# Attention rebuilt around halves of a batch: row-tiled products of four at once, one stretch over the full array, one visit to the column tiles

### What is the reference?

```python
x = x + tanh(g_xattn[0]) * xattn0(layernorm(x), ctx)     # layer 0 of the attention
x = x + tanh(g_ffn[0]) * moe(layernorm(x))
x = x + tanh(g_xattn[1]) * xattn1(layernorm(x), ctx)     # layer 1 of the attention
x = x + tanh(g_ffn[1]) * linear(layernorm(x))
# xattn: q, k, v = x @ Wq + bq, ctx @ Wk + bk, ctx @ Wv + bv, in 16 heads of 8
#        softmax(q @ k.T / sqrt(8)) @ v, then @ Wo + bo
```

### What does the change do?

The stacked rows are laid out in another order, so that a head has 32 rows of its own at one of four places, and QS and KS (not masked, two buffers each) hold it. A product of a head is then a matmul over those 32 rows alone: row tile g, and column block c for the head 4g+c. The masks and QM go away, and with them the wait `q_masked`. A step is now two halves h, each for two groups: `max_and_scores` interleaves the eight max matmuls of the next two groups with the eight score matmuls of these two, four different row tiles and four different banks in turn; then the subtractions of both groups (`subtract_max`); then everything else over the full array in one stretch (first half: v projection, transposes for batch B+3, output projection of batch B-2, q and k projection; second half: both stacks of batch B+2); then one visit to the column tiles for two groups (`weighted`). The weighted sums have bank 6 alone, transposes bank 4, v bank 5, and 7 the projections of q, k and the output. Transposes run one batch further ahead, the output projection and the residual one batch later, and the parts of a tile are loaded four tiles ahead.

```diff
-            def max_pass(p, g, B):
-
-                if g == 0:
-                    wait(pe, q_masked, B + 1)
-                    wait(pe, q_masked3, B + 1)
-                    wait(pe, k_stacked, B + 1)
-                wait(pe, max_got, B * 4 + (g - 1))
-                for j in range(J):
-                    mm = pe.matmul(bank[g % 2][:, j * P:(j + 1) * P], QM[:, p, g, j, :], KS[:, p, g, :],
-                                   start=True, stop=True)
...
+            def max_matmul(p, g, c):
+
+                u = slice(32 * g, 32 * g + 32)
+                return pe.matmul(bank[g % 2][:, c * P:(c + 1) * P], QS[u, p, c, :], KS[u, p, c, :],
+                                 start=True, stop=True)
+
+            def score_matmul(p, g, c):
+
+                u = slice(32 * g, 32 * g + 32)
+                return pe.matmul(bank[2 + g % 2][:, c * P:(c + 1) * P], KS[u, p, c, :], QS[u, p, c, :],
+                                 start=(c == 0), stop=False, skip_group_check=True)
...
+            def max_and_scores(pm, hm, p, h, B):
+
+                wait(pe, max_got, B * 4 + (2 * h + 2))
+                wait(pe, exp_done, B * 4 + 2 * h)
+                for c in range(J):
+                    for u in range(2):
+                        mm = max_matmul(pm, 2 * hm + u, c)
+                        if c == J - 1:
+                            mm.then_inc(max_mm, 1)
+                    for u in range(2):
+                        score_matmul(p, 2 * h + u, c)
...
+                        subtract_max(p, h, B)
+                        if h == 0:
...
+                                v_project(layer, q, B + 1)
...
+                                wait(pe, q_stacked, B + 2)
+                                transposes(layer, i + 1 + p, q, B + 3)
+                            if not end:
+                                wait(pe, split_done, B + 2)
+                            if b is None or b >= 2:
+                                o_project(layer, p, B - 2)
+                            if b is None or b + 2 < NB:
+                                qk_project(layer, p, B + 2)
...
+                                stacks(B + 2)
...
+                        if h == 1:
+                            weighted(p, 0, B)
+                        elif b != 0:
+                            weighted(q, 1, B - 1)
...
+                    maxima(2, B)
+                    if layer == 1 and ahead:
+                        tile_add(i + 2, p, n)
+                        before_tile_statistics(n)
+                    maxima(3, B)
...
+                        low_parts(layer, B + 2)
...
+                    if b != 0:
+                        turn_context(q, B - 1)
...
+                        residual(layer, i - 1, p, B - 2)
+                        before_statistics(layer, B - 2)
+                    if not end:
+                        maxima(0, B + 1)
...
+                    elif layer == 1 and ahead:
+                        normalised(layer, i + 2, p, B + 4)
```

544 lines of the change are left out of this document (258 added, 286 removed).

### What did one profiled run look like?

The page is one execution under the profiler, slowest core; times in us unless marked ns, Lnnn a source line. Parts: engine busy times, 40 slices in busy tenths (PEclk is TensorE's granted clock), DMA queues, the critical chain, the costliest instruction groups (busy, mean ns, idle before and its releaser), DMA issues.

```text
span 443.7 us, 10955 instructions
## 1 busy us (share of the span) xinstructions
PE 338.7 (76%) x3728; PEld 244.1 (55%) x3728; DVE 308.2 (69%) x898; ACT 202.5 (46%) x433; POOL 127.3 (29%) x149
## 2 busy tenths in 40 slices
PE   2888999999996558221775787348888888889995
PEld 1766777777764333220774663336655556556664
DVE  4698988989889884300233043366898888989895
ACT  1475867767743742000220111015666566556650
POOL 6020000000101117775043647143342243241021
PEclk9999999999996859865786859656999999999998
DMA  7954435342003032333000101332213112210003
GB/s 227 300 174 148 129 137 177 107 159 89 2 0 97 1 108 83 97 104 95 1 26 24 49 24 53 112 108 82 75 54 106 56 53 81 78 53 6 0 1 97
DMA packets 34620, 37.41 MB, mean 84 GB/s; under 512 B 3297, under 2 KB 28578, under 8 KB 34594
## 3 DMA queue, kind: packets, MB, share of 16 engines
q1 hardware_dynamic: 31074, 29.96, 21.1%
q0 software_dynamic: 2560, 6.30, 4.7%
q10 hardware_dynamic: 960, 0.82, 0.7%
HBM read 23.43 MB, written 13.63 MB: 84 GB/s over the span
## 4 chain that ended last, share of the span: by engine, by line
PE 42%; DVE 30%; issue 18%; POOL 4%; ACT 3%; DVEq 2%; DMA 1%; POOLq 0%; ACTq 0%
PE bank L444 6%; PE bank L489 6%; DVE NM L1065 5%; PE bank L690 5%; PE bank L465 4%; PE bank L476 4%; PE bank L473 3%; DVE STORE_A L1082 3%; PE bank L436 3%; POOL expert_parts L371 2%; PE bank L497 2%; DVE HL L1072 2%; PE bank L700 2%; PE bank L622 2%; DVE BIG L1338 1%
## 5 line engine op out<-in xcount | busy, mean ns | idle before, releaser
L1065 DVE TENSOR_REDUCE NM<-bank 128x4 bf16<-128x512 f32 x128 | 87.1, 682 | 13.8 <-PE bank L465 10.8
L820 ACT ACTIVATE STORE_B<-bank 128x512 f32<-128x512 f32 x128 | 76.6, 598 | 41.4 <-PE bank L476 39.4
L476 PE MATMUL bank<-negid_b,NM 128*128 128x128 bf16 x512 | 50.6, 222 | 8.7 <-DVE NM L1065 8.4
L476 PEld LDWEIGHTS bank<-negid_b,NM 128*128 128x128 bf16 x512 | 38.0, 99 | 29.8 <-DVE NM L1065 17.2
L489 PE MATMUL bank<-STORE_B,VM 128*32 128x128 f32 x1024 | 54.1, 285 | 0.0
L320 POOL TENSOR_TENSOR RS<-VE,minus_half 128x12 f32<-128x12 f32 (+3 forms) x8 | 11.1, 1382 | 140.7 <-DVE VE L959 140.7
L465 PE MATMUL bank<-KS,STORE_A 128*128 128x128 f16 x512 | 51.1, 225 | 0.0
L473 PE MATMUL bank<-STORE_A,KS 128*128 128x512 f16 x128 | 49.7, 388 | 0.0
L444 PE MATMUL bank<-HL,SEL 128*128 128x128 f16 x512 | 42.2, 230 | 2.9 <-DVE HL L1072 2.8
L690 PE MATMUL bank<-STORE_A,EGU 128*64 128x64 f32 x256 | 20.5, 296 | 31.2 <-issue 31.2
L371 POOL DMA_INDIRECT expert_parts<-ROUTE,DST x32 | 31.6, 988 | 40.6 <-DVE ROUTE L1422 31.7
(11 more groups left out here) (151 smaller groups left out, 656.0 us busy)
## 6 DMA issues: line engine op xcount, KB each, us to landing
expert_parts<-ROUTE SPq DMA_DIRECT2D x16, 512.0 KB
ROUTE<-expert_parts SPq DMA_DIRECT2D x16, 512.0 KB, 3.4
EGU<-in_egu SPq DMA_DIRECT2D x16, 256.0 KB, 2.8
CXB<-in_ctx SPq DMA_DIRECT2D x32, 64.0 KB, 1.8
ED<-in_edown SPq DMA_DIRECT2D x16, 128.0 KB, 2.7
token_table<-TB SPq DMA_DIRECT2D x2, 1024.0 KB, 5.6
X<-in_x SPq DMA_DIRECT2D x4, 256.0 KB, 6.9
out<-EGU SPq DMA_DIRECT2D x4, 256.0 KB, 2.5
```

Of the source, the lines that this page charges most:

```text
L476: mm = pe.matmul(t[:, j * P:(j + 1) * P], NM[:, g, j:j + 1].to_broadcast([P, P]), negid_b[:, :], start=False, stop=(j == J - 1))
L820: act.activation(E[:, g, :], bank[2 + g % 2][:, :], ACT.Exp, scale=SCALE).then_inc(exp_done, 1)
L1065: dve.tensor_reduce(NM[:, g, :], bank[g % 2][:, :].rearrange("p (j k) -> p j k", j=J), AXX, ALU.max).then_inc(max_got, 1)
```

### What were the times without the change?

| | us |
|---|---|
| median of 3 runs | 443.95 (442.9 to 444.92) |
| profiled execution | 445.46 |
| its span, first to last instruction | 443.7 |
| PE busy | 338.7 (76%) |
| DVE busy | 308.2 (69%) |
| ACT busy | 202.5 (46%) |
| POOL busy | 127.3 (29%) |

### Did it help?

New time over old: 0.9685, so faster.

The changed kernel took 430.79 us (median of 4 runs, 429.86 to 431.22), the one before beside it 444.09: a ratio of 0.9685, 95% interval 0.9662 to 0.9708. The forecast was 419, so of some 25 us forecast 13.3 came. The profiled execution took 429.86 us, its span is 427.7; PE is busy in 280.4 (66%), DVE in 274.2 (64%), ACT in 179.4 (42%), POOL in 126.9 (30%).

The account below looks back on a forecast made before the run. Layer 0 was bound by TensorE, layer 1 by VectorE, then a loop through three engines: 445.5-5.3-15-1.8-3.5+1.0 = 420.9, less 1.5: 419 us. Own range 410 to 428 (0.60); widened for rivals, 402 to 435 (0.83).

Parts of the forecast that it names:

- row tiles that work one by one: Rival, row-tiled stretches of both layers: matmuls go one after another, 0.68 us more a stretch, 435 us in all; chance 0.12.
- The row tiles: TensorE's two stretches of 16 matmuls of 32 rows a batch: four run at once, 0.37 us a stretch.
- The loop of layer 0: Steady batches, layer 0: a loop through TensorE, ACT and VectorE sets 6.36 us a batch, against 6.80; 5.3 us gained.
- The loop of layer 1: Steady batches, layer 1: the chain with VectorE's five more pieces takes 7.0 us a batch, against 8.51; 15 us gained.
- I take 0.34: Normalisation in layer 1: with GpSimd about done by then, it takes 0.34 us instead of the median 0.99.
- The rival that the normalisation still meets GpSimd: Rival, layer 1: normalisation still waits behind GpSimd's additions, 0.65 us a batch charged, 426 us in all; chance 0.11.
- The startup of PE only swaps order: Start of attention on TensorE: only the order of work changes, with no cost counted for it.
- the first batches lose two masks: First batches of both layers: masking copies go, gaining 1.5 us in layer 0 and 2.0 in layer 1.
- The tails: Ends of both layers: two residuals behind the last context and a delayed output projection cost 0.5 us a layer.
- clock 1.00: Sign (6), timeline after the change: the clock reads 1.00.
- The rival gave the fall 0.03: Rival, attention: the granted clock falls to its lower level for half of attention, factor 1.6; chance 0.03.
- The part between the layers: Work between the two attention layers: untouched by the change, no time counted.

Follow-up runs that it names:

- e5: Changed kernel with all 16 matmuls of each row-tiled stretch on the first row tile, giving another result; 454.82 us.
- e1: Changed kernel with output, q and k projections issued before v projection and transposes, and high parts ahead of ACT's copy of the transposes; 427.29 us.
- e3: Changed kernel with VectorE's three masking copies a batch put back as dead weight before the low parts; 440.35 us.
- e6: Changed kernel with GpSimd's three additions per tile of layer 1 cut to 32 columns each, giving another result; 424.0 us.
- e4: Changed kernel with the third and fourth context tile loads issued earlier on SyncE; 432.42 us.
- e7: Changed kernel with first max products and second stacks before the third tile's transposes, and that tile normalised after the first maxima, both layers; 433.48 us.
- e12: e11 with VectorE's input statistics of tiles 4 to 15 spread over its waits at the start of layer 0 instead of in two lumps; 407.97 us.
- e10: Changed kernel with tails reordered: eight next-part tiles normalised before the last context, four after; last output projection behind one group of next products; 423.55 us.
- after: The changed kernel itself, without follow-up edits, as the runs' reference; 430.79 us, ratio 0.9685 to the kernel before.
- e11: Changed kernel with e1's projection order, four edits at the starts (loads, third tile, low parts, GpSimd's power earlier) and e10's tails; 412.62 us.
- e2: Changed kernel with the row-tiled matmuls reordered so four in a row use the same row tile and bank; 438.28 us.

### Why was the prediction right and wrong?

The direction was right and the mechanism of the steady batches held. The size, 419, was not: 430.79 lies outside the forecast's own range of 410 to 428. It lies inside 402 to 435 only because that range was stretched to 435 for row tiles that work one by one, which e5 shows not to be the case; that the wider range held is luck.

- **The row tiles: right.** 0.37 forecast, 0.34 measured; 1.05 for one by one, 1.00 in e5. The reason given, by the column tiles, held, and the leaving of the row tiles, forecast at 0.14, took 59.11-58.96 = 0.15.
- **The loop of layer 0: right, to 0.15 us.** From the first matmul: high parts end 2.90 (3.05 forecast), low parts start 2.93, first maximum 4.36 (4.52), second 5.46, next stretch 6.21 (6.36). e1 and e3 show that it is the loop that counts and not an engine's list. What the forecast left out is that the last two periods have no more projections or stacks to make: 5.61 and 4.54 us, where the kernel before took 6.80 and 6.67; that is 3.3 of the 8.4.
- **The loop of layer 1: right in size, one term mis-sized.** 7.0 forecast, 7.28 measured, of which up to 0.16 comes from one batch at the lower clock. Whether the loop or DVE's list sets it is open (e3, e6). "I take 0.34" for the normalisation was right (median 336 ns); the contention did not go away, it went to the scaling, 936 instead of 290 ns. The rival that the normalisation still meets GpSimd had the cause and the wrong operation, 0.3 a batch of the 0.65 it charged.
- **The starts: wrong.** "The startup of PE only swaps order" and "the first batches lose two masks" took the gain of lost work and priced the swap at nothing. The swap put the third tile's load ahead of the first max products (2 us, e4, e7) and the statistics ahead of maxima in lumps (4.5 us in e12, the clock with it).
- **The tails: wrong in size.** +0.5 each, measured +2.75 and +3.55. The forecast counted the residuals and the output projection; it missed that twelve normalisations, spread between maxima before, now stood as two blocks ahead of the last batch. e10 takes all of it back.
- **The clock: the sign "clock 1.00" failed in places.** It was 1.00 in the steady batches of layer 0 but 0.97 over those of layer 1, with stretches of 0.50 at the start of layer 0 and in layer 1. The rival gave the fall 0.03 and needed half the attention at that level; here it is some 3 us at a time. Its factor of 1.6 came from a row at 17.32 us whose granted clock the profile gives as 1.00; the rows at either level (3.45 against 1.82 us) give 1.9.
- **The part between the layers** was called untouched. The top-8 to the first sum of parts in layer 1 took 154.0 us before and 155.7 after, and 153.1 to 159.2 in the other runs, with after's code there. Twelve of the thirteen runs of the changed code lie above the one profile of before, so a loss of some 3 us by the change is not excluded; neither it nor the part of the clock was separated.

Against the 12.9 us lost in starts and tails stand 2 (e4 or e7), 4.5 (e12) and 7.1 (e10) recovered, measured against after or e11 and not against the forecast. The start of layer 1 stays open: its term of -2.0 came as about -1.0 from the first sum of parts to the first context transpose, within the scatter of 27.6 to 29.5 between runs with one code.

### What carries over to other kernels?

When a change lengthens the pipeline, write out the first two and the last two steps as instructions in order, engine by engine, and price them like the steady ones: here the steady part was forecast to 0.3 us a batch and the edges, which nobody had drawn, cost about half of the forecast gain. Work without a deadline (statistics, normalisations for the next part) belongs where its engine waits, and not as a block ahead of something that another engine waits for. An engine that used to be full and now waits can also lose its clock for a stretch; look at the granted clock of the edges and of single batches, and not only at the mean. And when contention between two engines has gone from one instruction, look which one stands there now.

### What was not expected of the hardware?

- Row tiles of TensorE take their matmuls independently of program order: a matmul eight places behind, on another row tile, started 0.03 us after the first and before the second one of the first tile (e2).
- The granted clock fell to its lower level in the tail of layer 0 in some executions of the same code, after waits of 0.32, 1.00 and 1.09 us, and top-8 came some 3 us later (e2, e4). In the middle of layer 1 it fell after a wait of 1.11 us and within one of 0.99, and that batch took 8.59 us instead of 7.1 (after).
- A VectorE operation that took 291 to 293 ns in every batch can become 936 (median) with nothing in it changed. With GpSimd's addition cut from 512 columns to 32 it takes 282 (e6), and with VectorE's own work shifted 283 (e3).
